# A graph attention layer with residual and layer norm: masks in three parts, later node loads, and a rearranged finish

## The chip, the cores and the metric

The kernel runs on all 8 cores of one Trainium2 chip. Each core computes 1024 of the 8192 output rows on its own; nothing is exchanged between cores. The time is that of the slowest core, in device microseconds. The kernel before takes 159.45 us (median of three runs, 158.89 to 159.46).

## The reference

With x of 8192 x 256 and a 0/1 matrix adj of 8192 x 8192, the layer is a graph attention with one head, followed by a residual and a layer norm:

```python
H = X @ W_fc + b_fc
s_src = H @ w_att[:d]
s_dst = H @ w_att[d:]
scores = s_src[:, None] + s_dst[None, :] + b_att
scores = where(A > 0, scores, -1e9)
alpha = softmax(scores, axis=1)
x = layernorm(x + alpha @ H)
```

Within a row of the softmax the term s_src and the constant cancel. So a row's result is a sum over its neighbours j of exp(s_dst[j]) * x[j], divided by the sum of exp(s_dst[j]), and multiplied by W_fc once at the end.

## The kernel before

**Work units.** The 8192 nodes are 16 blocks of 512 (four tiles of 128 nodes, t = 0 to 3). The core's 1024 rows are two halves of 512 (four tiles of 128 rows, i = 0 to 3). A chunk n is one block for one half: 512 x 512 entries of adj, 1 MB as int32. There are 32 chunks. Chunks 0 to 27 take blocks 0 to 13, each for half 0 and then half 1; chunks 28 and 29 are blocks 14 and 15 for half 0, and chunks 30 and 31 are the same blocks for half 1. The eight row tiles accumulate in the eight PSUM banks from the first chunk to the last.

**SyncE (SP)** issues every load on one queue, in the order of the chunks: the chunk's `raw` tile (1 MB), and ahead of it, at the chunks that `LOAD_AT` names, the nodes of a block (`x_all`, 0.5 MB). `raw` has 5 buffers, so the load of chunk n waits until the mask of chunk n - 5 is made (`mask_made`).

**ScalarE (ACT)** turns `raw` into an fp16 mask by a sigmoid (`to_mask`, line 439), in `PARTS` = 2 instructions of 1024 columns, that is two node tiles each; each part releases PE by itself. Ahead of every even chunk up to 28, and of chunk 29, it makes the high half of the block's weighted nodes (`high`, line 420: four instructions of 256 columns). At a new segment of blocks it rescales the four banks of half 1 (`rescale_high`, line 430).

**VectorE (DVE)** computes a block's s_dst (`scores`, line 501), the running maximum of a segment (`start_top`, `finish_top`), the low half of the weighted nodes (`low`, line 541), the rescaling of half 0 (`rescale_low`, line 549), the running sum of all nodes (`add_block`, line 568, folded by `fold` and kept by `keep_prior`), and the finish. What it does in which chunk's turn is written out by hand in `SCORE_AT`, `SPREAD_AT`, `ADD_AT`, `FOLD_SLOT` and `TOTAL_SLOT`.

**GpSimd (POOL)** raises e to the scores (line 387), one instruction per block, once `finish_top` has the maximum.

**TensorE (PE)** runs the 32 products of a chunk (`products`, line 776; two per pair of tiles t, i, for the high and low half). Ahead of a chunk in `SPREADS` it broadcasts a maximum (`broadcast_top`, line 762), ahead of chunk `TOTAL_SLOT` the sum of all nodes (`total_nodes`, line 769). A product waits for its mask part, for `g_set` of its node tile and, in the first chunk of a segment, for the rescaling of its bank:

```python
if i == 0 and t % (JT // PARTS) == 0:
    pe.wait_ge(*mask_made(n, t * PARTS // JT))
if opens and s and t == 0:
    pe.wait_ge(rescaled[h], IT * (s - 1) + i + 1)
```

**The finish** of a row tile r is: sum with `prior` (DVE, line 618), reciprocal (DVE, 251), transpose (PE, 231), copy to SBUF (ACT, 238, `transposed`), product with W_fc (PE, 246), residual (DVE, 256), two statistics instructions (DVE, 261 and 265), variance plus epsilon (POOL, 274), power -0.5 (POOL, 276), for tiles 0 to 5 a shift (POOL, 284) and the normalisation on ACT (289), for tiles 6 and 7 the normalisation on DVE (294), and the store (SP, 303). Tiles 0 to 3 are finished between the products of chunks 30 and 31 (`between_steps`), tiles 4 to 7 between and behind the last products of chunk 31 (`between_tiles`). At the end all engines read a flag that tells whether a slower general path must run; it isn't taken here.

## Time and profile before

| What | Value |
|---|---|
| Median of three runs | 159.45 us |
| The profiled execution's own time | 159.0 us |
| Its span, slowest core (core 0) | 157.2 us |
| Spans of the eight cores | 155.7 to 157.2 us |
| PE busy | 138.7 us, 88% |
| DVE busy | 114.3 us, 73% |
| ACT busy | 112.7 us, 72% |
| POOL busy | 28.4 us, 18% |
| Moved by DMA | 43.49 MB, mean 277 GB/s |

The span runs from the first to the last instruction of a core; the execution's own time is 1.8 us more. Times in the rows are microseconds from the start of the span. Busy shares are averages over the whole span. In the timelines neighbouring instructions of one kind stand in one row with their count, and what stands in brackets is the idle time of the engine before them and what ended it. "PEld" is the weight load of PE, which overlaps with its matmuls; a "q" behind an engine's name is its sequencer.

### The profile page before, as it was taken

The numbers are of one execution on the slowest core, as the hardware profiler recorded it, in microseconds if no ns is written. First come the engines' busy times: TensorE is split into PE (matmuls) and PEld (weight loads), VectorE is DVE, ScalarE is ACT, GpSimd is POOL, SyncE is SP. The second block draws the span as 40 slices with busy tenths as digits, with TensorE's granted clock in tenths as the row PEclk, the third lists the DMA queues.
The fourth block names the chain that finished last, engine by engine and source line by source line (L and its number), as shares of the span: only waits on it lengthen the run. The fifth ranks groups of instructions, "written<-read, shape, count | busy, mean of one in ns | idle before, by whom it ended". The sixth has DMA issues, their size and how long they took to land.

```text
span 157.2 us, 3289 instructions; the slowest of 8 cores (155.7 to 157.2 us)
## 1 busy us (share of the span) xinstructions
PE 138.7 (88%) x1183; PEld 117.8 (75%) x1183; DVE 114.3 (73%) x401; ACT 112.7 (72%) x175; POOL 28.4 (18%) x58
## 2 busy tenths in 40 slices
PE   6988838969999987999999978999999999999930
PEld 6877626848888865888887856888888888887810
DVE  0289495199739497989899999374998994457780
ACT  3135659299998955998949488899888999633430
POOL 3400300310070000080000310130004300055270
PEclk9999995999999999999999999999999999999995
DMA  4999999999999999999999999999999991000325
GB/s 112 218 323 304 357 342 311 360 360 336 309 337 347 345 353 342 338 323 345 303 317 306 310 330 342 365 325 330 347 342 346 331 352 77 4 0 0 136 65 77
DMA packets 7650, 43.49 MB, mean 277 GB/s; under 512 B 848, under 2 KB 1104, under 8 KB 3536
## 3 DMA queue, kind: packets, MB, share of 16 engines
q1 hardware_dynamic: 7632, 43.26, 83.4%
q8 instruction: 10, 0.16, 0.4%
q14 instruction: 8, 0.07, 0.2%
HBM read 42.21 MB, written 1.05 MB: 275 GB/s over the span
## 4 chain that ended last, share of the span: by engine, by line
DMA 43%; PE 37%; ACT 9%; DVE 4%; POOL 2%; issue 2%; SPq 0%; ACTq 0%
DMA raw<-in_adjT 39%; PE banks L776 32%; ACT mask L439 6%; DMA x_all<-in_x_nodes 4%; PE banks L246 3%; ACT G L420 2%; POOL rstd L276 1%; PE banks L231 1%; DVE junk_dve L501 1%; DVE mask L632 1%; ACT banks L430 1%; PE banks L762 1%; POOL var L274 1%; DVE Zf L618 1%; PE banks L769 0%
## 5 line engine op out<-in xcount | busy, mean ns | idle before, releaser
L776 PE MATMUL banks<-G,mask 128*128 128x257 f16 x1024 | 119.3, 275 | 9.6 <-ACT mask L439 8.6
L776 PEld LDWEIGHTS banks<-G,mask 128*128 128x128 f16 x1024 | 99.0, 98 | 27.8 <-issue 10.0
L439 ACT ACTIVATE mask<-raw,step_bias 128x1024 f16<-128x1024 int32 x62 | 67.4, 1140 | 15.0 <-DMA raw<-in_adjT 15.0
L387 POOL TENSOR_TENSOR e<-euler,above 128x4 f32<-128x4 f32 (+1 forms) x15 | 17.5, 1179 | 99.8 <-DVE above L526 99.8
L420 ACT ACTIVATE G<-x_all,e 128x256 f16<-128x256 f32 x64 | 27.1, 496 | 4.1 <-POOL e L387 4.0
L541 DVE SCALAR_TENSOR_TENSOR G<-x_all,e,G 128x256 f16<-128x256 f32 x64 | 26.7, 481 | 4.5 <-ACT G L420 4.4
L501 DVE CUSTOM_DVE_ANT_0 junk_dve<-x_all,wd 128x256 bf16<-128x256 f32 x60 | 21.6, 421 | 0.3 <-DMA x_all<-in_x_nodes 0.3
L549 DVE TENSOR_SCALAR banks<-banks,e 128x257 f32<-128x257 f32 x28 | 11.7, 485 | 9.5 <-PE banks L776 6.7
L568 DVE TENSOR_TENSOR xsum<-xsum,x_all 128x1024 f32<-128x1024 f32 x14 | 17.1, 1220 | 0.0
L430 ACT ACTIVATE banks<-banks,e 128x257 f32<-128x257 f32 x28 | 10.7, 439 | 1.8 <-PE banks L776 1.8
L246 PE MATMUL banks<-consts,ZT 128*128 128x256 f32 x32 | 8.2, 382 | 0.0
L518 DVE TENSOR_REDUCE top<-banks 128x1 f32<-128x128 f32 x8 | 2.3, 290 | 7.8 <-PE banks L762 7.8
L238 ACT ACTIVATE ZT<-banks 128x256 f32<-128x256 f32 x8 | 3.1, 382 | 6.4 <-PE banks L231 6.4
L256 DVE SCALAR_TENSOR_TENSOR y<-banks,rden,xb 128x256 f32<-128x256 f32 x8 | 3.9, 481 | 4.9 <-PE banks L246 4.9
L758 PE MATMUL banks<-warm 128*128 128x128 f16 x71 | 6.1, 255 | 1.1 <-DVE warm L620 1.1
L758 PEld LDWEIGHTS banks<-warm 128*128 128x128 f16 x71 | 5.5, 117 | 1.1 <-DVE warm L620 1.1
L289 ACT ACTIVATE y<-y,shift_out,rstd 128x256 f32<-128x256 f32 x6 | 3.6, 596 | 3.5 <-POOL shift_out L284 3.5
L246 PEld LDWEIGHTS banks<-consts,ZT 128*128 128x128 f32 x32 | 5.5, 190 | 0.6
L274 POOL TENSOR_SCALAR var<-mv 128x1 f32<-128x1 f32 x8 | 1.9, 231 | 20.5 <-DVE mv L265 20.3
L501 DVE DVE_READ_ACCUMULATOR2_ANT s_dst<- 128x1 f32 x64 | 5.3, 83 | 0.0
L618 DVE TENSOR_TENSOR Zf<-prior,banks 128x257 f32<-128x257 f32 x8 | 3.3, 417 | 2.4 <-PE banks L776 2.4
L276 POOL TENSOR_TENSOR rstd<-var,mhalf 128x1 f32<-128x1 f32 x8 | 4.6, 573 | 0.7
(72 smaller groups left out, 66.3 us busy)
## 6 DMA issues: line engine op xcount, KB each, us to landing
raw<-in_adjT SPq DMA_DIRECT2D x32, 1024.0 KB, 16.3
x_all<-in_x_nodes SPq DMA_DIRECT2D x16, 512.0 KB, 17.2
out<-y SPq DMA_DIRECT2D x1, 512.0 KB, 3.0
consts<-in_W_att SPq DMA_DIRECT2D x1, 259.5 KB, 3.1
out<-y SPq DMA_DIRECT2D x1, 256.0 KB, 4.0
out<-y SPq DMA_DIRECT2D x2, 128.0 KB, 3.3
```

The lines of the kernel that those rows point to most:

```text
L246: last = nc.tensor.matmul(y_bank(r), ZT[:, r % 2, k * P:(k + 1) * P], Wsb[:, k, :], start=(k == 0), stop=(k == KD - 1))
L276: nc.gpsimd.tensor_tensor(rstd[:, r:r + 1], var[:, r:r + 1], mhalf[:, :], ALU.pow).then_inc(f.rstd_set, 1)
L387: nc.gpsimd.tensor_tensor(e[:, cols], euler[:, 0:JT + with_factor], above[:, cols], ALU.pow).then_inc(e_set, 1)
L420: nc.scalar.activation(g_slot(b)[:, t, 0, 0:D], x_all[:, b * JT + t, :], ACT.Copy, scale=e[:, at:at + 1])\
L430: nc.scalar.activation(bank(r)[:, 0:E1], bank(r)[:, 0:E1], ACT.Copy, scale=e[:, rescale(s)])\
L439: nc.scalar.activation(mask[:, n % MSK, at], raw[:, n % RAW, at], ACT.Sigmoid, bias=step_bias[:, 0:1], scale=200.0).then_inc(mask_set, 1)
L501: nc.vector.tensor_tensor_reduce(out=junk_dve[:, t % 2, :], in0=x_all[:, t, :], in1=vector, scale=1.0, scalar=0.0, op0=ALU.mult, op1=ALU.a ...
L541: nc.vector.scalar_tensor_tensor(out=g[:, t, 1, 0:D], in0=x_all[:, j, :], scalar=e[:, at:at + 1], in1=g[:, t, 0, 0:D], op0=ALU.mult, op1=A ...
L549: nc.vector.tensor_scalar(bank(r)[:, 0:E1], bank(r)[:, 0:E1], e[:, rescale(s)], None, ALU.mult)\
L568: nc.vector.tensor_tensor(xsum[:, :, :], first, x_all[:, q * JT:(q + 1) * JT, :], ALU.add).then_inc(xsum_set, 1)
L758: nc.tensor.matmul(bank(5)[:, 0:P], warm16[:, :], warm16[:, :], start=True, stop=True)
L776: return nc.tensor.matmul(bank(h * IT + i)[:, 0:E1], mask[:, n % MSK, at:at + P], g_slot(b)[:, t, part, 0:E1], start=(b == 0 and t == 0 an ...
```

## The change

The mask of chunks 17, 19, 20, 21, 22, 26, 27 and 28 is made in three instructions, of 512, 512 and 1024 columns; the others stay at two of 1024. Blocks 12 to 15 of the nodes are loaded ahead of chunks 21, 22, 26 and 27 (before: 19, 20, 25 and 26), and their scores are computed one turn later. The maxima of segments 6 and 7 are broadcast one chunk later, that of segment 7 in the middle of chunk 26; segment 6 uses another bank, which DVE sets to zero once. The fold and the total of all nodes stand one chunk later.

On ACT the last rescaling and the first copy of a transposed tile stand between the masks of chunks 30 and 31. In the finish the reciprocals of four tiles are one instruction, epsilon comes in as a third, constant group of statistics (so the POOL instruction that added it is gone), tiles 4 to 7 are transposed one tile later, and their DVE work is in plain order. SP's wait for the four stores stands behind the closing barrier of the block. What is left out of the diff declares names, or belongs to the general path.

```diff
@@ -49,15 +49,23 @@
-PARTS = 2
+LAST_OPENED = AT[(SEG_START[SEGS - 1], 1)]
+SMALL_FIRST = (17, 19, 20, 21, 22, 26, 27, 28)
+PART_AT = {n: (0, 1, 2, JT) if n in SMALL_FIRST else (0, 2, JT) for n in range(1, NCH)}
+MASKS_MADE = {n: sum(len(PART_AT[m]) - 1 for m in range(1, n + 1)) for n in range(NCH)}
-SOURCE_SLOT, BIAS_SLOT, FOLD_SLOT, TOTAL_SLOT, GUARD_SLOT = 6, 12, 26, 28, 29
-ADD_AT = (None,) + tuple(min(q + 8, 20) for q in range(1, 11)) + (20, 22, 23, 26, 26)
-CONSTANTS = 12
+SOURCE_SLOT, BIAS_SLOT, FOLD_SLOT, TOTAL_SLOT, GUARD_SLOT = 6, 12, 27, 29, 29
+ADD_AT = (None,) + tuple(min(q + 8, 20) for q in range(1, 11)) + (20, 22, 23, 26, 27)
+CONSTANTS = 14
+EPS_STATS = 6
+STATS = EPS_STATS + 3
...
@@ -72,15 +80,16 @@
-SCORE_AT = (None, 0, 2, 2, 4, 4, 5, 9, 10, 11, 16, 17, 19, 20, 24, 25)
-LOAD_AT = SCORE_AT[:NB - 2] + (25, 26)
-SPREAD_AT = (None, 1, 3, 6, 12, 18, 21, 26)
-SPREAD_BANK = (0, 0, 1, 4, 5, 6, 3, 7)
-SPREADS = {n: s for s, n in enumerate(SPREAD_AT) if s}
+SCORE_AT = (None, 0, 2, 2, 4, 4, 5, 9, 10, 11, 16, 17, 20, 21, 25, 26)
+LOAD_AT = SCORE_AT[:NB - 4] + (21, 22, 26, 27)
+SPREAD_AT = (None, (1, 0), (3, 0), (6, 0), (12, 0), (18, 0), (22, 0), (26, 3))
+SPREAD_BANK = (0, 0, 1, 4, 5, 6, 4, 7)
+ZEROED = 3
+SPREADS = {n: s for s, (n, t) in enumerate(SPREAD_AT[1:], 1)}
...
@@ -182,15 +191,15 @@
-        def mask_made(n, part=PARTS - 1):
-            return mask_set, (n - 1) * PARTS + part + 1
+        def mask_made(n, part=-1):
+            return mask_set, MASKS_MADE[n] if part < 0 else MASKS_MADE[n - 1] + part + 1
-        def mask_part(part):
-            return slice(part * CW // PARTS, (part + 1) * CW // PARTS)
+        def mask_part(n, part):
+            return slice(PART_AT[n][part] * HW, PART_AT[n][part + 1] * HW)
...
@@ -246,19 +255,19 @@
-        def reciprocal(dve, f, r):
-            dve.wait_ge(f.zf_set, r + 1)
-            nc.vector.reciprocal(rden[:, r:r + 1], Zf[:, r % IT, D:E1]).then_inc(f.rden_set, 1)
+        def reciprocals(dve, f, h):
+            dve.wait_ge(f.zf_set, (h + 1) * IT)
+            nc.vector.reciprocal(rden[:, h * IT:(h + 1) * IT], Zf[:, :, D]).then_inc(f.rden_set, 1)
-            dve.wait_ge(f.rden_set, r + 1)
+            dve.wait_ge(f.rden_set, r // IT + 1)
-            nc.vector.bn_stats(stats[:, r, :], y[:, r, :]).then_inc(f.stats_set, 1)
+            nc.vector.bn_stats(stats[:, r, 0:EPS_STATS], y[:, r, :]).then_inc(f.stats_set, 1)
...
@@ -271,9 +280,7 @@
-            nc.gpsimd.tensor_scalar(var[:, r:r + 1], mv[:, r, 1:2], EPS, None, ALU.add).then_inc(f.var_set, 1)
-            pool.wait_ge(f.var_set, r + 1)
-            nc.gpsimd.tensor_tensor(rstd[:, r:r + 1], var[:, r:r + 1], mhalf[:, :], ALU.pow).then_inc(f.rstd_set, 1)
+            nc.gpsimd.tensor_tensor(rstd[:, r:r + 1], mv[:, r, 1:2], mhalf[:, :], ALU.pow).then_inc(f.rstd_set, 1)
...
@@ -302,7 +309,8 @@
-        block = ctx.enter_context(nc.Block())
+        body = ExitStack()
+        block = body.enter_context(nc.Block())
...
@@ -336,13 +342,13 @@
+            ahead = sp.mark_branch_hint_location()
-            sp.wait_ge(stored, 16 * 4)
...
@@ -366,6 +372,8 @@
+            nc.gpsimd.memset(stats[:, :, EPS_STATS:STATS - 1], 0.0).then_inc(const_set, 1)
+            nc.gpsimd.memset(stats[:, :, STATS - 1:STATS], EPS * D).then_inc(const_set, 1)
...
@@ -434,8 +442,8 @@
-                for part in range(PARTS):
-                    at = mask_part(part)
+                for part in range(len(PART_AT[n]) - 1):
+                    at = mask_part(n, part)
...
@@ -451,11 +459,14 @@
             for n, (b, h) in enumerate(CHUNKS):
                 if n:
                     to_mask(n)
-                if n + 1 in SECOND_OPENED:
+                if n + 1 in SECOND_OPENED and n + 1 != LAST_OPENED:
                     rescale_high(SECOND_OPENED[n + 1])
+                if n == LAST_OPENED:
+                    rescale_high(SEGS - 1)
+                    transposed(act, fast, 0)
                 if n + 1 in OPENED:
                     high(OPENED[n + 1])
-            for r in range(IT):
+            for r in range(1, IT):
                 transposed(act, fast, r)
                 if r == IT - 1:
                     normalise_act(act, fast, 0)
...
@@ -517,6 +528,8 @@
+                if s == ZEROED:
+                    nc.vector.memset(side(SPREAD_BANK[s]), 0.0).then_inc(side_zeroed, 1)
...
@@ -647,6 +661,8 @@
+                if n in SPREADS and not at_start:
+                    finish_top(SPREADS[n])
...
@@ -668,19 +684,15 @@
             dve.wait_ge(const_set, CONSTANTS)
             for r in range(IT):
                 sums(r)
-                reciprocal(dve, fast, r)
+            reciprocals(dve, fast, 0)
             dve.wait_ge(xb_set, RT)
             for r in range(IT):
                 end_of(dve, fast, r)
-            for r in range(IT, RT - 1):
+            for r in range(IT, RT):
                 sums(r)
-                reciprocal(dve, fast, r)
-            residual(dve, fast, IT)
-            sums(RT - 1)
-            reciprocal(dve, fast, RT - 1)
-            moments(dve, fast, IT)
-            deviation(dve, fast, IT)
-            end_of(dve, fast, IT + 1)
+            reciprocals(dve, fast, 1)
+            for r in range(IT, RT - 2):
+                end_of(dve, fast, r)
             end_of(dve, fast, RT - 2)
             end_of(dve, fast, RT - 1)
             normalise_dve(dve, fast, RT - 2)
...
@@ -791,10 +803,16 @@
                 b, h = CHUNKS[n]
                 s = segment_of(b)
                 opens, last_block = b == SEG_START[s], b == NB - 1
+                if n in SPREADS and SPREAD_AT[SPREADS[n]][1] == 0:
+                    broadcast_top(SPREADS[n])
+                if n == TOTAL_SLOT:
+                    total_nodes()
                 if n == 1:
                     pe.wait_ge(wvec_set, 2)
                 if n - 1 in SPREADS:
                     pe.wait_ge(top_set, SPREADS[n - 1] + 1)
+                    if SPREADS[n - 1] == ZEROED:
+                        pe.wait_ge(side_zeroed, 1)
                 if n == AT[(NB - LAST_BLOCKS, HALVES - 1)]:
                     pe.wait_ge(prior_set, len(TOTAL_PIECES))
                 if h == 0:
...
@@ -804,10 +822,12 @@
+                    if t and i == 0 and n in SPREADS and SPREAD_AT[SPREADS[n]][1] == t:
+                        broadcast_top(SPREADS[n])
-                    if i == 0 and t % (JT // PARTS) == 0:
-                        pe.wait_ge(*mask_made(n, t * PARTS // JT))
+                    if i == 0 and t in PART_AT[n]:
+                        pe.wait_ge(*mask_made(n, PART_AT[n].index(t)))
...
@@ -830,10 +850,10 @@
             def between_tiles(i):
-                if i >= 1:
-                    transpose_sums(pe, fast, IT + i - 1)
                 if i >= 2:
-                    project(pe, fast, IT + i - 2)
+                    transpose_sums(pe, fast, IT + i - 2)
+                if i >= 3:
+                    project(pe, fast, IT + i - 3)
             pe.wait_ge(warm_set, 1)
             warm_up(WARM_UP)
...
@@ -863,14 +883,11 @@
             pe.wait_ge(bias_set, 1)
             first_products()
             for n in range(1, NCH):
-                if n in SPREADS:
-                    broadcast_top(SPREADS[n])
-                if n == TOTAL_SLOT:
-                    total_nodes()
                 products(n)
-            transpose_sums(pe, fast, RT - 1)
             for r in range(RT - 2, RT):
-                project(pe, fast, r)
+                transpose_sums(pe, fast, r)
+                project(pe, fast, r - 1)
+            project(pe, fast, RT - 1)
             pe.wait_ge(held_set, 1)
             nc.tensor.matmul(bank(0)[:, 0:1], ones[:, :], held[:, :], start=True, stop=True).then_inc(held_mm, 1)
...
@@ -900,6 +917,9 @@
+        body.close()
+        nc.sync.wait_ge(stored, 16 * 4)
...
```

## Rows read from the trace of the kernel before

**Rows 1.** Windows, core 0: stretch, length, engine busy, granted clock, DMA share, GB/s.
```profile
82.00:100.00 18.00, 15.96 (x142) 13.32 (x140) 16.36 (x54) 13.67 (x21) 2.18 (x2) 1.00 1.00 327
100.00:120.00 20.00, 19.84 (x178) 17.02 (x176) 14.24 (x49) 18.64 (x28) 2.15 (x3) 1.00 1.00 340
```

**Rows 2.** Timeline of PE: start, us, line, shapes, count, idle time before.
```profile
41.86 14.39 PE L776 MATMUL banks<-G,mask 128*128 128x257 f16 x128
...
83.67 3.73 PE L776 MATMUL banks<-G,mask 128*128 128x257 f16 x32 [0.21 <-ACT mask L439]
...
92.31 3.72 PE L776 MATMUL banks<-G,mask 128*128 128x257 f16 x32 [1.12 <-ACT mask L439]
...
100.80 18.16 PE L776 MATMUL banks<-G,mask 128*128 128x257 f16 x160
...
118.80 0.38 PE L762 MATMUL banks<-diag,ones 128*128 128x128 f32 x2
...
126.14 0.72 PE L769 MATMUL banks<-xsum,ones 128*128 128x127 f32 x6
126.72 8.17 PE L776 MATMUL banks<-G,mask 128*128 128x257 f16 x72
```

**Rows 3.** Timeline of ACT, same columns; a wait for DMA ends with the landing.
```profile
91.02 2.19 ACT L439 ACTIVATE mask<-raw,step_bias 128x1024 f16<-128x1024 int32 x2 [2.68 <-DMA raw<-in_adjT]
...
99.60 2.19 ACT L439 ACTIVATE mask<-raw,step_bias 128x1024 f16<-128x1024 int32 x2 [0.64 <-DMA raw<-in_adjT]
101.69 1.69 ACT L420 ACTIVATE G<-x_all,e 128x256 f16<-128x256 f32 x4
...
120.29 2.19 ACT L439 ACTIVATE mask<-raw,step_bias 128x1024 f16<-128x1024 int32 x2 [0.46 <-DMA raw<-in_adjT]
...
129.75 1.50 ACT L430 ACTIVATE banks<-banks,e 128x257 f32<-128x257 f32 x4
131.18 4.26 ACT L439 ACTIVATE mask<-raw,step_bias 128x1024 f16<-128x1024 int32 x4
```

**Rows 4.** Timeline of DVE, blocks 14 and 15 and the last weights.
```profile
114.71 0.42 DVE L501 CUSTOM_DVE_ANT_0 junk_dve<-x_all,wd 128x256 bf16<-128x256 f32 x1 [0.27 <-DMA x_all<-in_x_nodes]
...
116.47 0.29 DVE L514 TENSOR_SCALAR diag<-ident,top_part 128x128 f32<-128x128 f32 x1
...
119.22 0.29 DVE L518 TENSOR_REDUCE top<-banks 128x1 f32<-128x128 f32 x1 [0.59 <-PE banks L762]
...
119.76 2.48 DVE L568 TENSOR_TENSOR xsum<-xsum,x_all 128x1024 f32<-128x1024 f32 x2
...
123.34 1.66 DVE L549 TENSOR_SCALAR banks<-banks,e 128x257 f32<-128x257 f32 x4
```

**Rows 5.** Timeline of POOL at the last weights.
```profile
119.99 3.11 POOL L387 TENSOR_TENSOR e<-euler,above 128x5 f32<-128x5 f32 x2 [16.35 <-DVE above L526]
```

**Rows 6.** Line 387 of the source: count, then shortest, median, longest ns.
```profile
L387 POOL TENSOR_TENSOR e<-euler,above x15: 1003/1167/2003, 17.8 to 122.0; 128x4 f32<-128x4 f32 x8, 128x5 f32<-128x5 f32 x7
```

**Rows 7.** Timeline of all engines, the finish of tiles 4 to 7.
```profile
148.17 0.18 DVE L265 BATCH_NORM_AGGREGATE mv<-stats 128x2 f32<-128x6 f32 x1
...
148.44 0.23 POOL L274 TENSOR_SCALAR var<-mv 128x1 f32<-128x1 f32 x1 [3.10 <-DVE mv L265]
...
151.40 0.18 DVE L265 BATCH_NORM_AGGREGATE mv<-stats 128x2 f32<-128x6 f32 x1
...
152.27 0.58 POOL L276 TENSOR_TENSOR rstd<-var,mhalf 128x1 f32<-128x1 f32 x1
...
152.88 0.41 DVE L294 TENSOR_SCALAR y<-y,mv,rstd 128x256 f32<-128x256 f32 x1 [0.18 <-POOL rstd L276]
```

**Rows 8.** Line 310 of the source, SP's branch: ns, and when.
```profile
L310 SPq COMPARE_BRANCH  x1: 59/59/59, 156.4 to 156.4; - x1
```

**Rows 9.** Line 92 of the source, SP's part of the closing barrier.
```profile
L92 SPq DRAIN  x1: 50/50/50, 156.9 to 156.9; - x1
```

**Rows 10.** Waits of SP's queue: total us, times, longest.
```profile
SPq L310 <- DMA out<-y: 1.9, 1, 1.9
```

More of the change, by code:

```diff
@@ L135, in build @@
         rden = sb("rden", [P, RT])
-        stats = sb("stats", [P, RT, 6])
+        stats = sb("stats", [P, RT, STATS])
         mv = sb("mv", [P, RT, 2])
-        var = sb("var", [P, RT])
         rstd = sb("rstd", [P, RT])
@@ L164, in build @@
         rescaled = [sem("rescaled0"), sem("rescaled1")]
+        side_zeroed = sem("side_zeroed")
         xsum_set, fold_set, prior_mm, prior_set = sem("xsum_set"), sem("fold_set"), sem("prior_mm"), sem("prior_set")
@@ L175, in __init__ @@
                 self.y_set, self.stats_set, self.mv_set = sem(path + "_y_set"), sem(path + "_stats_set"), sem(path + "_mv_set")
-                self.var_set, self.rstd_set, self.shift_set = sem(path + "_var_set"), sem(path + "_rstd_set"), sem(path + "_shift_set")
+                self.rstd_set, self.shift_set = sem(path + "_rstd_set"), sem(path + "_shift_set")
                 self.out_dve, self.out_act = sem(path + "_out_dve"), sem(path + "_out_act")
@@ L316, in _ @@
         def _(sp):
-            ahead = sp.mark_branch_hint_location()
             def load_nodes(q):
@@ L616, in sums @@
                     dve.wait_ge(fast.zt_mm, r - IT + 1)
-                    dve.wait_ge(fast.rden_set, r - IT + 1)
+                    dve.wait_ge(fast.rden_set, 1)
                 nc.vector.tensor_tensor(Zf[:, r % IT, 0:E1], prior[:, :], bank(r)[:, 0:E1], ALU.add).then_inc(fast.zf_set, 1)
@@ L638, in _ @@
             for n, (b, h) in enumerate(CHUNKS):
-                if n in SPREADS:
+                at_start = n in SPREADS and SPREAD_AT[SPREADS[n]][1] == 0
+                if at_start:
                     finish_top(SPREADS[n])
@@ L709, in _ @@
                         dve.wait_ge(slow.zt_mm, IT)
-                        dve.wait_ge(slow.rden_set, IT)
+                        dve.wait_ge(slow.rden_set, 1)
                     for t in range(IT):
@@ L745, in _ @@
                         nc.vector.tensor_copy(Zf[:, r % IT, D:E1], bank(IT + r % IT)[:, 0:1]).then_inc(slow.zf_set, 1)
-                        reciprocal(dve, slow, r)
+                    reciprocals(dve, slow, h)
                     for r in range(h * IT, (h + 1) * IT):
@@ L865, in _ @@
             for n in range(1, NCH):
-                if n in SPREADS:
-                    broadcast_top(SPREADS[n])
-                if n == TOTAL_SLOT:
-                    total_nodes()
                 products(n)
-            transpose_sums(pe, fast, RT - 1)
             for r in range(RT - 2, RT):
-                project(pe, fast, r)
+                transpose_sums(pe, fast, r)
+                project(pe, fast, r - 1)
+            project(pe, fast, RT - 1)
             pe.wait_ge(held_set, 1)
```

## The prediction

> **What bounds the kernel now.** I read the windows first, then PE's timeline, then the engines that PE waits for, and last the finish. From 82 to 120 us the DMA engines are busy all the time at 327 to 340 GB/s, and the granted clock is 1.00, the upper level of 2.4 GHz [rows 1]. PE is busy 15.96 of 18.00 us in the first of the two windows and 19.84 of 20.00 in the second: in the first it starves, in the second it doesn't. PE's timeline says where. A chunk without a wait takes (14.39 - 3.73) / 3 = 3.56 us from start to start, and PE idles on a mask of ACT ahead of chunk 17 (at 83.67), 19 (92.31, 1.12 us) and 20, and is just late at 21 (100.80) [rows 2]. ACT in turn waits for the landing of `raw` there, at 91.00 for chunk 19 and 99.58 for chunk 21 [rows 3]. After 100.80 PE runs without a gap to the finish. So there are two independent places to win in: the starts of chunks 17 to 22, bound by DMA, and what lies behind the last product.
>
> In the finish POOL sets the end. The statistics of tile 4 are there at 148.35, those of tile 7 at 151.58, but POOL's four groups form a queue from 148.44 on and the last power ends at 152.85; DVE's normalisation then runs at 152.88 [rows 7]. SP sits 1.9 us on the stores, until 156.4 [rows 8, 10], and only then drains (156.9) into the barrier that ends the span at 157.2 [rows 9].
>
> **Loads and masks, chunks 17 to 22.** Half a megabyte at 327 to 340 GB/s [rows 1] is 1.55 to 1.6 us. Blocks 12 and 13 go behind `raw` 20 and 21, so `raw` 19 lands at 91.00 - 1.6 = 89.4, `raw` 20 about 3.2 us earlier than before, `raw` 21 at 99.58 - 1.6 = 98.0, and `raw` 22 when it did before, since by then the same bytes are through. Each of the two loads now also stands behind SP's wait for one or two more `raw` buffers; that costs nothing as long as the queue holds several megabytes, which the full DMA share shows [rows 1].
>
> A part of 512 columns is not in the trace. Its bounds are the 256-column copy, 0.40 us from start to start, and the 1024-column mask, 1.04 (four copies take 1.69, four masks 4.26) [rows 3]. On the line between them it takes 0.62 from start to start and 0.71 in all, against 1.13 for the first part before; I take that, as both ends are one engine with one pass over the columns. So PE is released 0.42 us earlier (bounds 0 and 0.64), and ACT pays 0.20 per chunk (bounds -0.24 and +1.04), 1.6 us over eight chunks, hidden where ACT waits for a landing anyway.
>
> Chunk 21 then starts at 98.0 + 0.75 + 0.1 = 98.9, against 100.80. Chunk 22 follows at 98.9 + 3.56 + 0.2 for the broadcast = 102.7. It also needs its mask: ACT ends mask 21 at 98.0 + 2.29 = 100.3, the copies for block 11 take 1.60, and the first part is ready at about 102.7. Before, chunk 22 started at 104.5 (100.80 + 3.73). That is 1.75 us ahead, and the stride of 3.56 carries it to chunk 26, at 102.8 + 4 x 3.56 = 117.0.
>
> **Chunks 26 to 30, where I expect most of that to be lost.** Block 15 now lands behind `raw` 26, one megabyte ahead of `raw` 27, whose landing (120.27 [rows 3]) doesn't move: 120.27 - 3.1 = 117.2, against 114.7 before [rows 4]. From that landing to the maximum's matrix DVE takes 116.76 - 114.71 = 2.05, so to 119.3. PE reaches the middle of chunk 26 at 117.0 + 2.8 = 119.8 and isn't held. The maximum starts on DVE 0.42 after PE's broadcast began (118.80 to 119.22 [rows 2, 4]), at 120.2, and POOL 0.77 later (119.22 to 119.99 [rows 4, 5]), at 121.0. POOL's power for block 14 ends 2.00 us later, at 123.0. It took 2.00 beside DVE's running sum, which began 0.23 before it [rows 4 to 6], and 1.17 in the median; the running sum of block 14 still stands right behind `finish_top`, so I take 2.00.
>
> The Trainium skill, "SBUF — State Buffer", section "SBUF: two separate sides", states that a VectorE instruction with two inputs in SBUF and a GpSimd one exclude each other for whole instructions. By that the 2.00 us stay wherever the running sum begins first, and the sum below is unchanged; without it the block's power would end at 122.2, and chunk 30 would start 0.5 earlier.
>
> ACT makes mask 27 from 120.29 to 122.58 (1.04 + 1.04 + 0.20 = 2.29), waits for the power until 123.1, and then has no break: copies of block 14 to 124.7, mask 28 to 127.0, copies of block 15 to 128.6, masks 29 and 30 to 132.8 at 2.09 each, and the rescaling, which the change puts behind mask 30, at 0.36 per bank to 134.3 for the fourth [rows 3]. PE needs that fourth bank 6 products after the start of chunk 30 (0.67 us), so chunk 30 can't effectively start before 133.6. Before it started at 126.72 + 2 x 3.56 = 133.84 [rows 2]. The gain at chunk 30 is 0.2 us on core 0. DVE's chain comes to nearly the same: it rescales half 0 in 1.66 us behind the power [rows 4], so chunk 28 starts at about 125.6; then the total of all nodes, 0.58 (126.14 to 126.72 [rows 2]), and chunk 29 at about 129.9, 30 at 133.4. The bounds: with all 1.75 kept, and with a further loss of 0.4 for waits at chunk 29 or for the copies of tiles 0 and 1 around mask 31. The first of these copies stands between rescaling and mask 31, the second behind it at about 137.5, some 0.2 us ahead of the product that needs it.
>
> **The finish.** Per tile POOL loses one instruction, 0.23 and a gap of 0.08 (148.44 to 148.75 is 0.31) [rows 7]. What is then late next is DVE: tiles 4 to 7 come every (151.40 - 148.17) / 3 = 1.08 us [rows 7], while POOL needs about 1.0 without the addition. The statistics of tile 4 come about 0.3 us earlier, as the fourth sum and its reciprocal no longer stand between residual and moments; one tile later on PE takes back a part, already counted. So those of tile 7 are ready at 151.58 - 0.3 = 151.28, the power runs from 151.36 to 151.94, and the normalisation at 151.97 instead of 152.88: 0.9 us. The bounds are 0.3 (only the last addition goes) and 1.3 (four of them, 4 x 0.31). SP's wait now stands behind the barrier: the branch and the drain, 0.5, and the barrier, 0.3, run while the stores are under way [rows 8, 9]. Landing to end was 157.2 - 156.4 = 0.8, and I leave 0.1 for the wait itself: 0.7 (bounds 0 and 0.8). The two fills on POOL at the start, DVE's zeroing of a bank in chunk 6 and the fewer reciprocals cost nothing: ACT and POOL wait for the constants' load meanwhile, and PE is not waiting for DVE in chunk 7; uncovered they would be some tenths.
>
> **The sum.** 0.2 + 0.9 + 0.7 = 1.8 us off the profiled execution's own 159.0 gives 157.2. That execution lies 0.45 below the median of the three runs, within their spread, so I keep 157.2.
>
> **The rivals.**
> A: the lead of 1.75 us lasts to the end, because ACT keeps up. Against it stands ACT's chain from the landing at 120.27, for it the slack before: its last mask ends at 135.44 [rows 3], and PE comes to chunk 31 only after all of chunk 30, which starts at 133.84. 159.0 - 1.75 - 1.6 = 155.65.
> B: the span ends as late behind the landing as before, since something else closes the program. For it: nothing in the rows shows an end without the barrier. 159.0 - 0.2 - 0.9 = 157.9.
> C, the slower side: block 15 lands late. PE stands in order at the broadcast inside chunk 26 until DVE has its scores, and POOL, ACT and chunks 28 to 30 come behind it one for one. It decides from a landing later than 117.8 (119.8 less 2.05); at 119.6 it has eaten the 1.8 us, and from 120.4, behind `raw` 27, the kernel is slower by 0.8. Against it: the queue lands in order, with `raw` 27 behind it at 120.27. At 120.7 it would be 159.0 + 1.1 = 160.1.
> D: neither loads nor masks move anything, as another core is slowest and its chunks 17 to 22 are bound otherwise; then the finish alone, 157.4, inside the forecast's range.
>
> **How the numbers follow.** The forecast with D has 0.66, between 156.5 and 158.2; A (all or most of the lead) 0.14; B 0.11; C 0.09, half of it only eating the gain. 0.5% is 0.8 us, about what a measurement of this kernel can tell from no change, so faster means under 158.65: forecast, A and most of B, 0.87; same 0.09; slower 0.04. The range for 8 in 10 is 156.1 to 158.4: half of A below and half of C above stay out.
>
> **What would show it.** Right: mask 21 starting at about 98.0 on core 0 and chunk 22 near 102.8; no idle PE between; idle PE of about a microsecond in front of chunk 28 with POOL's 2.0 us instruction ahead of it; four banks rescaled at about 134.3 and the lead down to some tenths; in the finish powers spaced by 1.08 with DVE as the releaser; the last landing within 0.1 us of the span's end. Wrong: a lead over 1 us at chunk 30 (A), 0.8 us behind the last landing (B), PE idle inside chunk 26 on the maximum (C), or a 512-column part far from 0.71.

## The result: 156.86 us, and the profile after

The kernel after took 156.86 us (median of six runs, 156.39 to 157.17), the kernel before 158.89 beside it: a ratio of 0.987, 95% interval 0.983 to 0.991. That is 2.1 us faster (1.5 to 2.7); 157.2 was forecast. The profiled execution took 156.41 by its own time, with core 2 the slowest at a span of 154.7 us. Of after_again, a second measurement of the same kernel, one execution of six (158.34) is marked as of a slower state of the chip and is left out of the times given below. The lines below are of core 2, those ahead of the prediction of core 0, so absolute times are compared by means over the eight cores, in a table further down.

The windows of the kernel after, columns as in [rows 1]:

```profile
82.00:100.00 18.00, 17.87 (x162) 15.50 (x160) 16.04 (x52) 15.77 (x26) 2.18 (x2) 1.00 1.01 335
100.00:120.00 20.00, 19.68 (x178) 17.07 (x177) 14.66 (x53) 17.64 (x29) 2.98 (x2) 1.00 0.99 340
```

PE was busy 15.96 of the first 18 us before and is busy 17.87 now, at the same granted clock of 1.00 and the same DMA rate. That starvation is over. Where it went stands in PE's timeline:

```profile
88.27 14.39 PE L788 MATMUL banks<-G,mask 128*128 128x257 f16 x128
102.50 0.38 PE L774 MATMUL banks<-diag,ones 128*128 128x128 f32 x2
103.21 17.06 PE L788 MATMUL banks<-G,mask 128*128 128x257 f16 x152 [0.32 <-ACT mask L447]
120.11 0.38 PE L774 MATMUL banks<-diag,ones 128*128 128x128 f32 x2
...
121.70 3.72 PE L788 MATMUL banks<-G,mask 128*128 128x257 f16 x32 [0.32 <-ACT mask L447]
125.96 3.72 PE L788 MATMUL banks<-G,mask 128*128 128x257 f16 x32 [0.55 <-ACT mask L447]
129.52 0.72 PE L781 MATMUL banks<-xsum,ones 128*128 128x127 f32 x6
```

The waits of chunks 19 and 20 in [rows 2] are gone: four chunks run in one row from 88.27. New are a wait of 0.32 ahead of chunk 22 (103.21) and the waits ahead of chunks 27 (121.70) and 28 (125.96), where PE never stood before. What it waits for at the last two, from the timeline of all engines:

```profile
120.53 0.29 DVE L529 TENSOR_REDUCE top<-banks 128x1 f32<-128x128 f32 x1 [0.93 <-PE banks L774]
120.83 2.37 ACT L447 ACTIVATE mask<-raw,step_bias 128x512 f16<-128x512 int32 x3 [2.45 <-DMA raw<-in_adjT]
...
121.07 1.22 DVE L581 TENSOR_TENSOR xsum<-xsum,x_all 128x1024 f32<-128x1024 f32 x1
121.31 2.98 POOL L395 TENSOR_TENSOR e<-euler,above 128x5 f32<-128x5 f32 x2 [14.36 <-DVE above L539]
...
123.34 1.67 DVE L562 TENSOR_SCALAR banks<-banks,e 128x257 f32<-128x257 f32 x4 [1.06 <-POOL e L395]
123.39 1.71 ACT L428 ACTIVATE G<-x_all,e 128x256 f16<-128x256 f32 x4 [0.19 <-issue]
```

Read it downwards from PE's broadcast at 120.11: DVE's maximum at 120.53, POOL's first power 121.31 to 123.31 (2.00 of the 2.98 for two), and only then DVE's rescaling (1.06 us idle, released by POOL) and ACT's copies. ACT's mask 27 had ended at 123.20, so at this place the power and mask 27 come out nearly together. On six of the eight cores, this one among them, ACT's first copy starts 0.08 behind the power; on cores 4 and 5 the power is ready first, and the copies follow mask 27 without a break.

The finish, from the same view, answers to [rows 7]:

```profile
147.95 0.20 DVE L274 BATCH_NORM_AGGREGATE mv<-stats 128x2 f32<-128x9 f32 x1
148.23 0.55 POOL L283 TENSOR_TENSOR rstd<-mv,mhalf 128x1 f32<-128x1 f32 x1 [3.15 <-DVE mv L274]
...
149.32 0.55 POOL L283 TENSOR_TENSOR rstd<-mv,mhalf 128x1 f32<-128x1 f32 x1 [0.18 <-DVE mv L274]
...
151.18 0.20 DVE L274 BATCH_NORM_AGGREGATE mv<-stats 128x2 f32<-128x9 f32 x1
...
151.46 0.61 POOL L283 TENSOR_TENSOR rstd<-mv,mhalf 128x1 f32<-128x1 f32 x1 [0.51 <-DVE mv L274]
152.11 0.41 DVE L301 TENSOR_SCALAR y<-y,mv,rstd 128x256 f32<-128x256 f32 x1 [0.16 <-POOL rstd L283]
```

POOL's powers now follow DVE's statistics, 1.09 apart at first, and POOL idles before each; in [rows 7] they queued. And the end, by source line as in [rows 8, 9]:

```profile
L318 SPq COMPARE_BRANCH  x1: 59/59/59, 153.8 to 153.8; - x1
...
L920 SPq DRAIN  x1: 51/51/51, 154.3 to 154.3; - x1
L920 SPq EVENT_SEMAPHORE  x1: 17/17/17, 154.5 to 154.5; - x1
...
L921 SPq EVENT_SEMAPHORE  x1: 17/17/17, 154.6 to 154.6; - x1
```

SP branches at 153.8, with the stores still under way, goes through the barrier until 154.5, and meets the last landing at 154.6. The wait for `out` of [rows 10] isn't in SP's waits any more. The cover is only just long enough: 0.1 us.

Means over the eight cores of each profiled execution, worked out from the traces (starts of the chunks' first products; "30 behind raw 27" is chunk 30's start less that landing; "finish" runs from the end of tile 0 of chunk 31 to the end of the last normalisation; "end" from the last landing to the end of the span):

| kernel | chunk 22 | 26 | 28 | 30 | 30 behind raw 27 | power 14 | finish | end |
|---|---|---|---|---|---|---|---|---|
| before | 103.69 | 118.18 | 125.89 | 133.01 | 13.48 | 2.00 | 9.15 | 0.77 |
| after | 101.98 | 116.35 | 124.97 | 132.71 | 13.04 | 2.00 | 8.31 | 0.03 |
| mid_only | 102.12 | 116.88 | 125.44 | 133.19 | 13.11 | 2.00 | 9.15 | 0.77 |
| tail_only | 103.79 | 118.27 | 125.97 | 133.09 | 13.15 | 2.00 | 8.66 | 0.05 |
| end_undone | 101.49 | 116.01 | 124.74 | 132.48 | 13.13 | 2.00 | 8.31 | 0.77 |
| loads_undone | 103.41 | 117.71 | 126.22 | 133.97 | 14.12 | 2.00 | 8.31 | 0.05 |
| early_top | 103.71 | 118.16 | 125.28 | 132.99 | 13.21 | 2.00 | 8.31 | 0.03 |
| parts_undone | 102.72 | 117.13 | 126.37 | 134.08 | 13.88 | 2.00 | 8.31 | 0.03 |
| sum_early | 102.01 | 116.55 | 124.58 | 132.34 | 12.63 | 1.16 | 8.31 | 0.03 |
| add_back | 101.86 | 116.37 | 124.95 | 132.70 | 13.05 | 2.00 | 8.63 | 0.03 |
| top_and_copies | 101.82 | 117.38 | 124.67 | 132.39 | 12.74 | 1.16 | 8.31 | 0.03 |

The lead is 1.71 at chunk 22, 1.83 at chunk 26, 0.92 at chunk 28, 0.30 at chunk 30. The finish gives 0.84, the end 0.74: 1.9 in all. The two profiled executions differ by more, 159.0 - 156.41 = 2.6, since the last store took 3.00 us from issue to landing in the one before and 2.33 in the one after. That this belongs to the change is not shown: mid_only, with the old finish, and tail_only, with the old masks and loads, both have 2.34, and kernels with the whole change have 2.33 to 2.82.

### The profile page after: what moved, and what is told of

It is laid out like the page before. It is cut to its first block, busy times and chain, and to the rows that moved or that the text cites. A ratio compares the mean times of both kernels' runs of the same rounds, so it can differ in the third digit from the quotient of the medians.

```text
span 154.7 us, 3291 instructions; the slowest of 8 cores (152.8 to 154.7 us)
## 1 busy us (share of the span) xinstructions
PE 138.4 (89%) x1183; PEld 117.6 (76%) x1183; DVE 113.5 (73%) x396; ACT 114.2 (74%) x183; POOL 27.2 (18%) x52
## 4 chain that ended last, share of the span: by engine, by line
DMA 55%; PE 26%; ACT 10%; issue 3%; DVE 3%; POOL 1%; SPq 1%; ACTq 0%; POOLq 0%
DMA raw<-in_adjT 55%; PE banks L788 21%; ACT mask L447 7%; PE banks L255 4%; ACT G L428 3%; PE banks L240 1%; DVE mask L645 1%; DVE y L265 1%; DVE stats L270 1%; POOL e L395 1%; POOL rstd L283 0%; PE banks L781 0%; DVE y L301 0%; SPq L326 0%; SPq L329 0%
## 5 line engine op out<-in xcount | busy, mean ns | idle before, releaser
L447 ACT ACTIVATE mask<-raw,step_bias 128x1024 f16<-128x1024 int32 (+1 forms) x70 | 68.9, 1041 | 15.8 <-DMA raw<-in_adjT 15.8
L395 POOL TENSOR_TENSOR e<-euler,above 128x4 f32<-128x4 f32 (+1 forms) x15 | 18.1, 1224 | 100.5 <-DVE above L539 100.5
L283 POOL TENSOR_TENSOR rstd<-mv,mhalf 128x1 f32<-128x1 f32 x8 | 4.5, 557 | 21.2 <-DVE mv L274 21.2
L774 PE MATMUL banks<-diag,ones 128*128 128x128 f32 x16 | 3.3, 287 | 0.4 <-DVE diag L525 0.4
L270 DVE BATCH_NORM_STATS2 stats<-y 128x6 f32<-128x256 f32 x8 | 3.4, 427 | 0.3
```

The costliest lines, as they stand in the source:

```text
L395: nc.gpsimd.tensor_tensor(e[:, cols], euler[:, 0:JT + with_factor], above[:, cols], ALU.pow).then_inc(e_set, 1)
L447: nc.scalar.activation(mask[:, n % MSK, at], raw[:, n % RAW, at], ACT.Sigmoid, bias=step_bias[:, 0:1], scale=200.0).then_inc(mask_set, 1)
```

## Experiments

**The two halves.** mid_only is the kernel after with the finish and the end of the kernel before (reciprocals tile by tile, the addition on POOL, SP's wait ahead of its branch); tail_only is the kernel before with those parts of the kernel after.

> The kernel before with the changes to loads, masks, broadcasts and the copies ahead of mask 31 alone; finish and final wait as before. My theory (a lead of 1.7 us at chunk 22 that ACT's chain behind the landing of raw 27 gives back): 0.2 to 0.4 us faster than before, 158.5 to 158.7, and a lead of 0.3 at chunk 30. Rival 1, the lead is kept: 1.7 us faster, about 157.2. Rival 2, the landing of the last store, 0.67 us quicker after the change, belongs to the earlier work: 0.9 to 1.1 faster and a landing 2.3 us behind its issue.

> The kernel before with the rearranged finish and SP's final wait behind the barrier alone. My theory: 0.84 (finish) + 0.74 (barrier) = 1.6 us faster than before, 157.3; 2.2 if the quicker landing of the last store (2.3 us instead of 3.0) comes from the finish. Rival, the middle stage brings most: under 0.5 us faster.

mid_only took 158.61 us (ratio 0.997, 0.994 to 1.000), tail_only 157.54 (0.989, 0.985 to 0.993). So of the 2.1 us the masks and loads bring about 0.4, with zero still in the interval, and the finish and the end 1.8. Both fit their theories, and the rivals that give the middle stage the larger part are out. In mid_only chunk 30 is no earlier than in the kernel before (133.19 against 133.01), as this execution's `raw` 27 landed 0.55 later; behind that landing it gains 0.37. The last store landed after 2.34 in both kernels, so its quicker landing belongs neither to the earlier work nor to the finish. In tail_only the finish is 0.35 longer than in the kernel after, and the place is visible on DVE (core 4):

```profile
147.63 0.20 DVE L268 BATCH_NORM_AGGREGATE mv<-stats 128x2 f32<-128x9 f32 x1
...
148.08 0.48 DVE L259 SCALAR_TENSOR_TENSOR y<-banks,rden,xb 128x256 f32<-128x256 f32 x1 [0.26 <-issue]
```

DVE idles 0.26 ahead of the residual of tile 6, on all cores, though its product has ended; "issue" says that the profile shows nothing it waits for. Why stays open; no other kernel here has it at this place.

**The end.**

```diff
@@ SyncE, after-kernel with the wait back ahead of the branch
             again = sp.value_load(flag[0:1, 0:1], min_val=0, max_val=1)
+            sp.wait_ge(stored, 16 * 4)
...
         body.close()
-        nc.sync.wait_ge(stored, 16 * 4)
```

> The changed kernel with SP's wait for the stores back ahead of its branch. My theory: the span ends 0.75 us behind the last landing instead of 0.03, so 0.7 us slower than the changed kernel, about 157.6. Rival 1: nothing (the end of the program lies elsewhere), 156.9. Rival 2, the wait's place also made the last store land sooner: 1.4 slower, 158.3, and a landing 3.0 us behind its issue.

157.96 us (ratio 0.994, 0.991 to 0.997), 1.1 slower than the kernel after, with intervals of some 0.5 on each. The waits of SP on core 6, and its branch and drain by source line:

```profile
SPq L318 <- DMA out<-y: 1.4, 1, 1.4
```

```profile
L318 SPq COMPARE_BRANCH  x1: 59/59/59, 154.3 to 154.3; - x1
...
L921 SPq DRAIN  x1: 51/51/51, 154.8 to 154.8; - x1
```

SP waits 1.4 us for the stores, branches when they are in, at 154.3, and drains 0.5 later, as in [rows 8, 9]. The span ends 0.77 behind the last landing against 0.03. The end alone is 0.74 by the profile; rival B is out.

**The loads.**

```diff
-LOAD_AT = SCORE_AT[:NB - 4] + (21, 22, 26, 27)
+LOAD_AT = SCORE_AT[:NB - 4] + (19, 20, 25, 26)
```

> The changed kernel with blocks 12 to 15 loaded ahead of chunks 19, 20, 25 and 26 again; scores and broadcasts stay. My theory: chunk 22 starts 1.2 to 1.4 us later than in the changed kernel, but chunk 28 waits for ACT's chain behind the landing of raw 27, which doesn't move, so chunk 30 starts at most 0.2 later and the time stays within 0.2 us, 156.9 to 157.1. Rival, the lead is worth its size: 1.3 us slower, 158.2.

157.58 us (ratio 0.990, 0.987 to 0.993), 0.5 above the kernel after by the ratios, with as much again for the intervals. The expectation missed: chunk 30 came 1.3 us later, not 0.2. The time says less than the trace: it lies between the 157.1 of the theory and the 158.2 of the rival. PE's timeline and POOL's, core 4:

```profile
119.75 0.38 PE L774 MATMUL banks<-diag,ones 128*128 128x128 f32 x2
119.97 4.61 PE L788 MATMUL banks<-G,mask 128*128 128x257 f16 x40
125.60 3.72 PE L788 MATMUL banks<-G,mask 128*128 128x257 f16 x32 [1.02 <-ACT mask L447]
```

```profile
120.94 2.98 POOL L395 TENSOR_TENSOR e<-euler,above 128x5 f32<-128x5 f32 x2 [14.26 <-DVE above L539]
```

Chunk 27 follows 26 without a wait, so mask 27 isn't late; what chunk 28 waits for is mask 28, which ACT makes behind the copies, and these wait for the power. The broadcast stands inside chunk 26, so it starts when PE gets there, and the power 1.2 behind it. Chunk 28 stands 8.51 behind chunk 26, as it does in the kernel after (8.62): the delay of chunk 26 goes through one for one. So another theory has to be tested: what binds chunk 28 is the chain from PE's broadcast, not ACT's from the landing of `raw` 27.

**The place of the broadcast.** early_top undoes the loads as above, and the scores and the broadcast with them.

```diff
-SCORE_AT = (None, 0, 2, 2, 4, 4, 5, 9, 10, 11, 16, 17, 20, 21, 25, 26)
-LOAD_AT = SCORE_AT[:NB - 4] + (21, 22, 26, 27)
+SCORE_AT = (None, 0, 2, 2, 4, 4, 5, 9, 10, 11, 16, 17, 19, 20, 24, 25)
+LOAD_AT = SCORE_AT[:NB - 2] + (25, 26)
...
-SPREAD_AT = (None, (1, 0), (3, 0), (6, 0), (12, 0), (18, 0), (22, 0), (26, 3))
+SPREAD_AT = (None, (1, 0), (3, 0), (6, 0), (12, 0), (18, 0), (22, 0), (26, 0))
```

> The kernel after with blocks 12 to 15 of nodes loaded and scored as early as in the kernel before (loads in chunks 19, 20, 25, 26, scores in 19, 20, 24, 25) and the last broadcast ahead of tile 0 of chunk 26 instead of tile 3. Against loads_undone, which kept the broadcast at tile 3, only the scores and the broadcast move. Theory (chunks 27 and 28 hang on the broadcast): the lead at chunks 22 and 26 is lost as in loads_undone (chunk 26 about 1.2 us later than in the kernel after against the same raw landings), but chunk 28 begins 7.4 to 7.7 us behind chunk 26 instead of 8.5, so that chunk 30 is within 0.3 us of the kernel after; the power for block 14 is free of the running sum or not, which decides 0.8 of it. The time is 156.6 to 157.2. Rival (what costs in the middle of the kernel after is the masks in three parts and the order of ScalarE's copies, not the broadcast): chunk 28 stays 8.5 behind chunk 26, chunk 30 is 1.2 later than in the kernel after as in loads_undone, and the time is 157.6.

PE's timeline, core 4:

```profile
117.55 0.38 PE L774 MATMUL banks<-diag,ones 128*128 128x128 f32 x2
117.77 10.84 PE L788 MATMUL banks<-G,mask 128*128 128x257 f16 x96
128.44 0.73 PE L781 MATMUL banks<-xsum,ones 128*128 128x127 f32 x6
```

Three chunks in one row: nothing waits, although the power still takes 2.00. Chunk 28 stands 7.12 behind chunk 26 (expected 7.4 to 7.7), and chunk 30 only 0.28 later than in the kernel after, with the whole lead of 1.7 given up. The theory holds, the rival (masks in parts, order of copies) is out. The time, 156.26 (0.984, 0.981 to 0.987), is below what was expected (156.6 to 157.2) and not told apart from the kernel after. So the late loads bring the lead and the late broadcast, which they force, takes it back.

**The power.**

```diff
-ADD_AT = (None,) + tuple(min(q + 8, 20) for q in range(1, 11)) + (20, 22, 23, 26, 27)
+ADD_AT = (None,) + tuple(min(q + 8, 20) for q in range(1, 11)) + (20, 22, 23, 25, 27)
```

> The kernel after with one number changed: VectorE's running sum of block 14 is made in chunk 25 instead of chunk 26. In the kernel after, that sum runs beside GpSimd's power for block 14, which took 2.00 us there on all eight cores; powers of the same form with no such sum beside them took 1.13 to 1.17 us. Theory (the chain that hangs on TensorE's broadcast inside chunk 26 decides when chunks 27 and 28 begin): the power takes 1.1 to 1.2 us, ScalarE's copies and VectorE's rescaling begin about 0.8 earlier, the stretch from the start of chunk 26 to that of chunk 28 falls from 8.5 to 7.7 to 8.1 us, chunk 30 begins 12.3 to 12.8 us behind the landing of raw mask 27 instead of 13.05, and the time falls by 0.3 to 0.6 us. Rival 1 (ScalarE's masks behind the landing of raw mask 27 decide, as the prediction had it): the power is as short, but chunk 28 begins at the same distance behind chunk 26 and behind the landing, and the time is the same within 0.1. Rival 2 (the power is slow for another reason than the sum): it stays at 2.0 us and nothing moves.

156.01 us (0.983, 0.981 to 0.985). POOL's and PE's timelines, core 4:

```profile
120.64 2.14 POOL L395 TENSOR_TENSOR e<-euler,above 128x5 f32<-128x5 f32 x2 [14.80 <-DVE above L539]
```

```profile
121.01 3.72 PE L788 MATMUL banks<-G,mask 128*128 128x257 f16 x32 [0.30 <-ACT mask L447]
125.08 3.72 PE L788 MATMUL banks<-G,mask 128*128 128x257 f16 x32 [0.35 <-DVE G L554]
```

The two powers take 2.14 instead of 2.98, all of it from the first (2.00 to 1.16 on all cores), so the running sum beside it was the cause. Of the 0.84 us, chunk 30 gets 0.4. On six of eight cores it now stands 12.60 or 12.61 behind the landing of `raw` 27, and on the others 12.67 and 12.73. In the kernel after it is 12.60 and 12.62 on cores 4 and 5 and 12.80 to 13.56 on the other six. So 12.60 is what ACT's chain from that landing takes by itself: it binds two cores of the kernel after, and nearly all cores once the power is shorter. Because a gain this small needs the kernel after beside it, both ran once more on one chip, with a third kernel.

> The kernel after, unchanged, on one chip with the two kernels beside it, so that a few tenths can be told. Theory: 156.4 to 156.9 us, 0.3 to 0.5 above sum_early_again, chunk 30 beginning 13.0 us behind the landing of raw mask 27. Rival (sum_early gained nothing beyond the scatter of the runs): the two times agree within 0.15.

> sum_early a second time, beside the kernel after. Theory: GpSimd's power for block 14 again takes 1.16 us instead of 2.00, chunk 30 begins 12.6 us behind the landing of raw mask 27 instead of 13.0, and the time is 0.3 to 0.5 below after_again, 155.9 to 156.4. Rival: within 0.15 of after_again.

156.21 (five executions, 155.60 to 157.29) against 156.15 (155.66 to 156.47): 0.1 by the medians and 0.4 by the means, so the time doesn't tell the two kernels apart. The trace does: the power takes 1.16 again, and chunk 30 is 12.61 behind the landing against 12.90. The gain of 0.3 to 0.4 is shown at chunk 30 and not in the time.

**What is left behind the landing.** top_and_copies loads blocks 14 and 15 early again while 12 and 13 stay late, broadcasts ahead of chunk 26, makes the sum in chunk 24, and lets ACT copy two tiles of block 14 ahead of mask 27:

```diff
             for n, (b, h) in enumerate(CHUNKS):
+                if n + 1 == OPENING_LAST:
+                    high(OPENED[n + 1], range(2))
                 if n:
                     to_mask(n)
...
-                    high(OPENED[n + 1])
+                    high(OPENED[n + 1], range(2 if n + 1 == OPENING_LAST else 0, JT))
```

> The kernel after with blocks 14 and 15 loaded in chunks 25 and 26 and scored in 24 and 25, as in the kernel before, while blocks 12 and 13 stay late; the last broadcast stands ahead of chunk 26; VectorE's running sum of block 14 is made in chunk 24; and ScalarE makes the first two of the four copies of block 14 ahead of mask 27, in the time in which it waits for raw mask 27. Theory (everything behind the landing of raw mask 27 is ScalarE's chain, once the broadcast and the power are early): chunk 26 begins about 1 us later than in the kernel after, since its raw mask now lands behind block 15, but chunk 28 follows it after 7.1 to 7.3 us, chunk 30 begins 12.0 to 12.6 behind the landing of raw mask 27, and there is no stall for the rescaling inside chunk 30 (tile 0 of chunk 31 ends 10.3 behind it instead of 10.5). Time 0.1 to 0.4 below sum_early_again, 155.6 to 156.2. Rival (TensorE itself is the bound from chunk 26 on, as in early_top): chunk 30 begins 13.2 behind the landing, the time is that of early_top, 156.3.

PE's timeline and ACT's, core 4:

```profile
116.96 11.11 PE L791 MATMUL banks<-G,mask 128*128 128x257 f16 x96
```

```profile
119.13 0.91 ACT L429 ACTIVATE G<-x_all,e 128x256 f16<-128x256 f32 x2 [0.66 <-issue]
119.94 2.36 ACT L448 ACTIVATE mask<-raw,step_bias 128x512 f16<-128x512 int32 x3
```

The copies fit where they were meant to, the stall inside chunk 30 is gone (tile 0 of chunk 31 ends 10.31 behind it, against 10.49), but chunk 30 stands 12.74 behind the landing, not 12.0 to 12.6: chunk 26 is a microsecond later behind block 15, and behind it PE itself is the bound. On three cores chunks 26 to 28 follow one another without a wait; on the other five PE still waits 0.2 to 0.4 us ahead of chunk 27 (0.27 in the row above, 11.11 against 10.84 in early_top), and from chunk 27 on nowhere. 156.02 us (0.983, 0.981 to 0.985) is told apart neither from sum_early_again nor from the kernel after beside it. Both this kernel and sum_early are faster than the kernel before.

**The masks.**

```diff
-SMALL_FIRST = (17, 19, 20, 21, 22, 26, 27, 28)
+SMALL_FIRST = ()
```

> The kernel after with all masks in two parts of 1024 columns again. Theory: where a chunk waits for its raw mask (chunks 17, 22), TensorE is released 0.4 us later (a part of 1024 columns takes 1.13 us, one of 512 columns 0.71), so chunk 22 begins 0.4 later against the landing of its raw mask and chunk 26 inherits that; behind it chunk 28 follows chunk 26 at the same 8.5, so chunk 30 and the time are 0.3 to 0.5 us later. Rival (ScalarE's fixed cost of a third part, 0.2 us a chunk, is what chunks 27 to 30 lose): chunk 26 later by 0.4, but chunks 28 to 30 earlier by 0.2 or at the same place, and the time within 0.1 of the kernel after.

156.86 us (0.988, 0.985 to 0.991), 0.85 above sum_early on the same chip, but not told apart from the kernel after (0.987, 0.983 to 0.991), so the time shows no loss. PE's timeline and ACT's, core 4:

```profile
122.15 3.72 PE L788 MATMUL banks<-G,mask 128*128 128x257 f16 x32 [1.08 <-ACT mask L447]
126.37 3.72 PE L788 MATMUL banks<-G,mask 128*128 128x257 f16 x32 [0.50 <-DVE G L554]
```

```profile
120.86 2.19 ACT L447 ACTIVATE mask<-raw,step_bias 128x1024 f16<-128x1024 int32 x2 [2.84 <-DMA raw<-in_adjT]
123.37 1.70 ACT L428 ACTIVATE G<-x_all,e 128x256 f16<-128x256 f32 x4 [0.33 <-issue]
124.98 2.17 ACT L447 ACTIVATE mask<-raw,step_bias 128x1024 f16<-128x1024 int32 x2
```

Chunks 22 and 26 are 0.7 to 0.8 later, part of which is this run's later landings. The size missed: chunk 28 isn't 8.5 behind chunk 26 but 9.24, and chunk 30 is 0.84 further behind the landing. The wait of 1.08 ahead of chunk 27 isn't the reason: by the starts of the chunks PE waits there from 0.2 to 1.2 us, and chunk 28 stands 9.24 or 9.25 behind chunk 26 on all eight cores. Of the 0.72 above the 8.52 of loads_undone 0.42 is the first part of mask 28, which is made behind the copies and now takes 1.13 instead of 0.71: chunk 28 starts 0.26 behind its end, as in the kernel after. The other 0.30 is that ACT's copies start 0.38 behind the power instead of 0.08, on all cores, and "issue" says that the profile shows nothing they wait for. So the small first part matters at chunk 28, where I had counted only the cost of a third part. As there is no stall inside chunk 30 here, tile 0 of chunk 31 ends 0.63 further behind the landing than in the kernel after, and not 0.84.

**The addition.** add_back puts an addition of 0 on POOL ahead of each power:

```diff
+            nc.gpsimd.tensor_scalar(var[:, r:r + 1], mv[:, r, 1:2], 0.0, None, ALU.add).then_inc(f.var_set, 1)
+            pool.wait_ge(f.var_set, r + 1)
-            nc.gpsimd.tensor_tensor(rstd[:, r:r + 1], mv[:, r, 1:2], mhalf[:, :], ALU.pow).then_inc(f.rstd_set, 1)
+            nc.gpsimd.tensor_tensor(rstd[:, r:r + 1], var[:, r:r + 1], mhalf[:, :], ALU.pow).then_inc(f.rstd_set, 1)
```

> The kernel after with the GpSimd add of one column back ahead of each power of the finish (it adds 0, the epsilon stays where the kernel after has it). Theory (the finish lost GpSimd's add, and VectorE's spacing of 1.08 us became the bound): the stretch from the end of tile 0 of chunk 31 to the last normalised row, 8.31 us in the kernel after, grows by 0.5 to 0.7 (an add of 0.3 us and its wait, in a chain of four tiles where GpSimd's spacing becomes 1.2 to 1.3), and the time by as much. Rival (the finish is shorter because the reciprocals are made in one instruction for four tiles, or by the order of the zero rows): it stays within 0.15 of 8.31.

157.03 us (0.990, 0.987 to 0.992). POOL's timeline, core 4:

```profile
149.40 0.57 POOL L286 TENSOR_TENSOR rstd<-var,mhalf 128x1 f32<-128x1 f32 x1
...
150.60 0.57 POOL L286 TENSOR_TENSOR rstd<-var,mhalf 128x1 f32<-128x1 f32 x1
...
151.15 0.23 POOL L284 TENSOR_SCALAR var<-mv 128x1 f32<-128x1 f32 x1
151.46 0.58 POOL L286 TENSOR_TENSOR rstd<-var,mhalf 128x1 f32<-128x1 f32 x1
```

POOL is a queue again, at 1.20 a tile instead of 1.09, but the finish grows by 0.32, not 0.5 to 0.7: one addition's worth. The rest of the 0.84 is not the addition alone: the statistics of tile 7 come 7.17 behind tile 0 of chunk 31 instead of 7.45, and before the queue on POOL had run at 1.33 a tile. The difference lies between the shift of a tile and the addition of the next, 0.35 us from start to start before (149.42 to 149.77 on core 0) and 0.23 here; for the two tiles that it concerns that is the missing 0.24. Why it is shorter here no row shows.

## Why the prediction was right, and where it wasn't

**The total** came out by the terms of the sum: 0.2 + 0.9 + 0.7 were forecast, 0.2 to 0.4 (the middle), 0.84 and 0.74 were found. The middle's 0.2 is measured behind the rescaling: tile 0 of chunk 31 ends at 143.20 against 143.39. The profiled execution, for which the 157.2 was reckoned, took 156.41: 0.67 of these 0.8 are the quicker landing of the last store, which no term of the sum held: luck, as far as the runs show. By the medians the kernel is 2.1 us faster where 1.8 was forecast, and the interval of 1.5 to 2.7 holds both.

**Loads and masks** were right in mechanism and nearly in size. `raw` 21 landed at 96.76 in the mean over the cores, 1.4 earlier (1.6 forecast), the lead at chunk 22 was 1.71 (1.75), and the 16 parts of 512 columns took 0.712 us each (0.71), from the line between the 256-column copy and the 1024-column mask. That PE would not idle between chunks 21 and 26 missed: ahead of chunk 22, where the prediction let PE and the mask come out together, it waits 0.32 on core 2.

**Chunks 26 to 30** were right in size. The power for block 14 took 2.00 on all cores and chunk 30 lost all but 0.3 of the lead. On core 0 chunk 28 began at 125.11 (125.6 forecast), chunk 29 at 129.28 (129.9) and the fourth bank was rescaled at 133.66 (134.3), all about half a microsecond early, as the power began at 120.45 (121.0) with chunk 26 itself ahead of its forecast.

The microsecond of idle PE came in two halves: on core 0 the stretches from chunk 26 to 27 and from 27 to 28 are 0.58 and 0.60 longer than without a wait, where the prediction put all of it ahead of chunk 28.

The mechanism is the one of the prediction's sum. There ACT ends mask 27 at 122.58 and waits for the power until 123.1, so that chunk 30 hangs, by half a microsecond, on the broadcast that PE makes inside chunk 26, and not on the landing of `raw` 27. The runs show both chains at this distance. sum_early made the power 0.84 shorter and brought chunk 30 nearer to the landing by 0.4 (0.5 by the prediction), until ACT's chain from the landing held it at 12.60. loads_undone made chunk 26 1.4 later, and chunk 30 came 1.3 later.

What was wrong is the argument against rival A, which names ACT's chain from the landing at 120.27 as what takes the lead. That chain alone, 12.60 to the start of chunk 30, would let it start at 132.87 on core 0 and leave 1.0 of the 1.75. What takes the rest is the chain from the broadcast: maximum, power, rescaling and copies hang on PE's own progress. I then read my own sum in the way of that argument: I expected at most 0.2 of loads_undone, as if the landing were the fixed point, though the sum itself moves chunk 30 with chunk 26.

Rival C had the broadcast as its cause too, but only where block 15 lands so late that PE waits for it. In the kernel after PE waited there on no core; what cost was that the broadcast stood late in PE's order. The wait does occur in kernels with the same middle stage: 0.44 and 0.27 us on two cores of end_undone, and 0.07 on one of after_again.

**The power and the running sum.** In the trace before, the first power stands beside two running sums: the two take 2.48 with the gap between them [rows 4], where the single one in the kernel after takes 1.22. So the power is 0.84 longer beside a sum that began 0.23 ahead of it, and a sum that begins while the power runs is hardly longer: the second of the two takes 1.23. The loss goes with what is left of the sum. The power of block 8, of four columns, begins 0.73 behind a sum and takes 1.35, where 1.00 is usual for four columns. And the change made a second such place: the power of block 12 took 1.17 before and takes 2.00 after, as its running sum now stands right behind its maximum. It costs little: PE waits at most 0.24 ahead of chunk 24, which opens that block. The Trainium skill, "SBUF — State Buffer", section "SBUF: two separate sides", states that whichever of the two starts first holds the shared pair of SBUF ports for its whole instruction. For a sum that is first the runs agree (2.00 against 1.16); for a power that is first they don't: on core 0 of the kernel before the running sum that began 0.10 into the power of block 10 took 1.22, and that power 1.21. The measurement decides: in these kernels the order that costs is a GpSimd power behind a VectorE sum.

**The finish** came out by its working: the statistics of tile 4 are 0.27 earlier (0.3 forecast), those of tile 7 0.28, POOL waits for DVE before each power, and the last normalisation starts 0.84 earlier. **The end** gave 0.74 of 0.8, with a reserve of 0.1 us that the prediction hadn't looked at. On core 7 of tail_only the last store landed after 1.84 us, and the span ended 0.12 behind the landing instead of 0.03: there the barrier is the end again.

## What to carry to other kernels

A lead won early in a pipeline isn't lost to whatever stands next to the loss in the profile: take two chains that end within some tenths of each other as two candidates, and ask of each which event it hangs on, a landing or the progress of the engine that is being sped up. Where a step is moved later to make room for transfers, count the chain that starts at it, engine by engine, and shorten that chain first; here one running sum moved by a chunk brought chunk 30 as much nearer to the landing (0.3 to 0.4 us) as the whole rearrangement of loads and masks had (0.4), though the time tells neither from nothing. At the end of a program, look for a wait that can stand behind the closing barrier; here it was worth 0.74 us by the trace, for as long as the transfer lasted longer than the barrier.
